# Second attention: query rows made by Pool, denominators inverted in compact form, selection one tile later

## The chip, the cores and the metric

The kernel runs as one program on one core of a Trainium2 chip. The metric is the device time of one execution in microseconds (us). The core has five engines with an instruction queue each: TensorE (PE, matrix products; its weight loads are listed apart as PEld), VectorE (DVE), ScalarE (ACT), GpSimd (POOL) and SyncE (SP, which here only issues transfers). Engines wait for each other by semaphores; a queue is worked off in order, so that an instruction that waits holds all behind it.

## What is computed

A gated layer pair over x of 32 x 64 rows of 256 numbers. Four parts follow each other: a first attention, a feed-forward part, a second attention and a mixture of experts. The change is in the second attention alone:

```python
x = x + jnp.tanh(g_xattn[1]) * _L1_xattn_ref(_layernorm(x, axis=-1), ctx_2048, ctx_2048, L1_xattn_gamma)

def _L1_xattn_ref(q, k, v, gamma):          # q, k, v: 32 x 64 x 256, 8 heads
    qh = q.reshape(B, h, dq, Lq)             # 8 rows of 256 to a head
    kh = k.reshape(B, h, dq, Lk)
    vh = v.reshape(B, h, dv, Lk)
    qk = jnp.einsum('bhdq,bhdl->bhql', qh, kh) * scale
    sm = jax.nn.softmax(qk, axis=-1)
    ret = jnp.einsum('bhql,bhdl->bhdq', sm, vh)
    return gamma * ret.reshape(B, Dv, Lq)
```

## The kernel before

The stage `attention1` (L947 to L1392) works on 16 tiles of 128 rows (two batch entries each); x stays in SBUF as `x_all`. A tile has 16 units (one head of one entry, scores of 256 x 256), 8 pairs of units and 4 quads.

One step of the loop works on several tiles, each at another stage. `step(s)` is written once for every engine, and `run_steps` lays it out for 16 tiles and a lag of 3, two steps to a round of the hardware loop; the first and the last steps are laid out apart. In step s:

- Query rows of tile s+1: x is normalised on ACT into `q_xn` and, rounded, into `q_hi` (`QueryParts.high`, L193, behind the exponentials of unit 5); Pool makes the rest `q_lo` (L199) and stores the three parts to DRAM (L207). SP loads them back in the layout of the score products, as operands `qop` and `kop` (L241, L248), one step later.
- Tile v = s-1: PE makes its scores `a_s` (L1305, buffered twice by pair), DVE their maxima `a_smax` (L1378) and negates them by halves (`a_neg`, L1363); PE turns them (L1229), ACT copies them (`a_neg_t`, L1167), and SP stores them as one more row of the operands (L1070, "half-maxima" below), so that the next product subtracts the maximum. The context is loaded (`a_ctx`, L1088) and turned into the values `a_vt` (L1336, L1207), with a row of ones.
- Tile t = s-2: PE makes the scores again, transposed and less their maxima (`a_st`, L1300, two buffers, by unit); ACT takes their exponentials into `a_prob` (L1188); PE multiplies them with the values by quads into `a_pv` (L1245, one buffer, "products"), and ACT copies each quad to `a_pv_sb` (L1173). With the row of ones, every 32 rows of `a_pv` hold 8 rows of weighted sums and one row of denominators.
- Tile o = s-3: products of its last quad; then PE gathers, by two products with constant matrices, the weighted sums (`sel_out`) and the denominators, spread over their rows (`sel_den`), into `a_misc` (L1260, `selected`, "selections"), behind units 6 and 8. ACT copies both back (`a_back`, L1202, behind the exponentials of unit 9); DVE takes the reciprocals of the denominators in two halves (`a_rden`, L1384, behind the maxima of pairs 5 and 6); Pool multiplies (`a_att`, L1145) and adds to x (L1147). DVE takes the statistics of the new rows a step later (L1389).

On PE, unit u makes the scores of both tiles, two products each; behind every second unit stand products of a quad's half. `spare` (L1275) is work without a use, which keeps PE busy while ACT copies `a_misc`. A unit's `a_st` product waits for the exponentials of the unit two before it. `a_misc` is one buffer for everything that is turned or selected.

At the end of the stage, the turned rows of the next stage's first group are made on PE (L263), ACT and DVE, behind the last step.

Of the kernel before, what the change touches and what calls it, by code (L numbers as in the profile page):

```python
# [13 lines left out]
P = 128  # L14
# [161 lines left out]
class QueryParts:  # L176
# [4 lines left out]
    def __init__(self, sb, sem):  # L181
        self.xn = sb("q_xn", [P, 2, D], F32)
        self.hi, self.lo = sb("q_hi", [P, 2, D], F32R), sb("q_lo", [P, 2, D], F32R)
        self.hi_ready, self.lo_ready = sem("q_hi_ready"), sem("q_lo_ready")
# [759 lines left out]
def attention1(nc, sem, keep, d):  # L944
# [15 lines left out]
    with ExitStack() as ctx:  # L960
        def sb(name, shape, dt):
# [24 lines left out]
        st_done, prob_ready, pv_done, pv_ready = (sem("a1_" + n) for n in ("st_done", "prob_ready", "pv_done", "pv_ready"))  # L986
        vt_done, vt_ready, sel_done, back_ready, rden_ready, att_ready, x_ready, st_ready = (
            sem("a1_" + n) for n in ("vt_done", "vt_ready", "sel_done", "back_ready", "rden_ready", "att_ready", "x_ready", "st_ready"))

# [11 lines left out]
        block = ctx.enter_context(nc.Block())  # L1001
        LAG = 3
        FILL = 18
# [39 lines left out]
        def _(sp):  # L1043
# [28 lines left out]
            def load_operands(t, h):  # L1072
# [28 lines left out]
        def _(pool):  # L1101
            operands.clear(pool, 1)
            pool.memset(wed_raw[:, 1], 0.0)
            pool.memset(vt[:], 0.0).then_inc(vt_cleared, 1)
# [3 lines left out]
            def step(s):  # L1108
                n, l, o = s.plus(-1), s.plus(-2), s.plus(-3)
                m = s.plus(1)  # L1110
                if prepared_here(m):
                    queries.low(pool, m)

                    after(pool, queries.lo_ready, m)
                    for h in range(2):
                        after_dma(pool, op_loaded[h], m.plus(-2), 8)
                if n.inside(TILES):
                    after_dma(pool, we_loaded, n)
                    after_dma(pool, wed_loaded, n, 1 + n.slot)
                if l.inside(TILES):  # L1120

                    after(pool, split_hi, l)
                    for k, (lo, src, hi) in enumerate(low_pieces(l)):
                        if l.slot == 1 and k:
                            op.then_inc(half_split, 1)
                            pool.wait_ge(half_split, l.rnd * 2 + k)
                        op = pool.tensor_tensor(lo, src, raw(hi), ALU.subtract)
                    op.then_inc(split_lo, 1)
                if prepared_here(m):
                    queries.store(pool, d, m)  # L1130
                if n.inside(TILES):

                    for hi, src in high_pieces(n):
# [8 lines left out]
                if o.inside(TILES):  # L1142
# [3 lines left out]
                    after(pool, att_ready, o)  # L1146
                    pool.tensor_tensor(at(x_all, o.n), at(x_all, o.n), att[:], ALU.add).then_inc(x_ready, 1)  # L1147

# [7 lines left out]
        def _(act):  # L1156
# [3 lines left out]
            def step(s):  # L1160
                v, t, o = s.plus(-1), s.plus(-2), s.plus(-3)
                def maxima_copied(w_, h):
# [11 lines left out]

                if s.known and s.n == TILES + LAG - 1:
                    norm.scalar(act, EARLY)
                for u in range(UNITS):
                    j = u // 2
# [34 lines left out]
            act.wait_ge(shared_lo, len(shared))  # L1213
            for dc in range(DC):
                turned.copy(act, FIRST, dc, s_ps[0][:, dc])
            turned.high(act, FIRST)

        @block.tensor
        def _(pe):
            def step(s):  # L1220
                v, t, o = s.plus(-1), s.plus(-2), s.plus(-3)

# [28 lines left out]
                def selected(w_, m):  # L1251
# [19 lines left out]
                def spare(count=2):  # L1271

                    if v.inside(TILES) and t.inside(TILES):
                        for g in range(count):
                            pe.matmul(misc[:, D:2 * D], lhsT=kop[v.slot][:, g % 2, 0:P], rhs=kop[v.slot][:, g % 2], start=True, stop=True)  # L1275

                for u in range(UNITS):
                    j, k = divmod(u, 2)
# [39 lines left out]
                    if u % 2 and u > 3:  # L1318
                        products(t, u // 4 - 1, u % 4 // 2)
                    if u in (6, 8):  # L1320
                        selected(o, u // 2 - 3)
                    if u == 11:
                        def before():
                            after(pe, neg_t_ready, t, 2)
                            after(pe, back_ready, o)
                            spare()
# [11 lines left out]

            run_steps(pe, step, TILES, LAG, 2)
            pe.wait_ge(turned.xn_ready, 1)  # L1340
            pe.wait_ge(smax_ready, TILES * PAIRS)
            for dc in range(DC):
                turned.transpose(pe, first_xn, dc, s_ps[0][:, dc], ident)

        @block.vector
        def _(dve):
# [6 lines left out]
            def step(s):  # L1353
                v, t, o, p = s.plus(-1), s.plus(-2), s.plus(-3), s.plus(-4)

# [9 lines left out]
                negated(t, 1)  # L1365
                if s.known and s.n == TILES + LAG - 1:
                    dve.wait_ge(st_ready, EARLY.stop)
# [5 lines left out]
                for j in range(PAIRS):  # L1373
                    if j == 4:
                        negated(v, 0)
                    if v.inside(TILES):
                        after(dve, s_done, v, PAIRS, j + 1)
                        dve.tensor_reduce(smax[:, v.slot, opposite(2 * j):opposite(2 * j) + 2].rearrange("p u q -> p (u q)"),  # L1378
                                          s_ps[j % 2][:].rearrange("p u (q n) -> p (u q) n", q=2), AX_X, ALU.max).then_inc(smax_ready, 1)
                    if j in (5, 6) and o.inside(TILES):  # L1380
                        cols = slice((j - 5) * P, (j - 4) * P)
                        after(dve, back_ready, o)
                        after(dve, att_ready, o.plus(-1))
                        dve.reciprocal(rden[:, cols], back[:, 1, cols]).then_inc(rden_ready, 1)  # L1384
                    if j == 1 and s.known and s.n == TILES + LAG:
                        turned.low(dve, FIRST)
# [727 lines left out]
```

## Time and profile before

| | before |
|---|---|
| median of 3 runs | 705.66 us (705.35 to 739.73) |
| the profiled execution | 705.66 us, its span 703.9 us |
| PE busy | 623.7 us (89%) |
| DVE busy | 501.7 us (71%) |
| ACT busy | 425.6 us (60%) |
| POOL busy | 283.7 us (40%) |

The span is the time from the first to the last instruction in the profile; 1.8 us lie around it. The second attention stands between 260 and 513.7 us of the span. In the tables of stretches, a column is the busy time of an engine, with the number of its instructions, and behind them come the clock that PE was granted (1.00 is full), the busy share of the DMA engines and what they moved. In the tables of groups, one line is all instructions of one line of the program and one form; "idle" is the time that the engine stood still just ahead of them, with what ended it. In the orders of time, a line is one instruction or several of a kind in a row (x8), from its start, with its length. A matrix product's end overlaps the next one's start, so that starts are compared.

### The profile page before, as it was taken

How to read it: one execution, taken by the hardware profiler on the slowest of the kernel's cores; microseconds unless marked ns; L12 is line 12 of the kernel's file. 1: busy time of each engine (PE TensorE's matmuls, PEld its weight loads, DVE VectorE, ACT ScalarE, POOL GpSimd, SP SyncE). 2: the span in 40 equal slices, each digit the busy share in tenths (PEclk: the TensorE clock that was granted, in tenths of full speed). 3: DMA queues.
4: the chain of work that ended last, by engine and by line, in shares of the span. 5: the costliest groups of instructions: out<-in, count | busy, mean ns of one | idle time of the engine just before them, and what ended most of it. 6: DMA issues, size and time to landing. Idle time of an engine off the chain costs nothing. (4 is left out here: it accounts for less than half of the span.)

```text
span 703.9 us, 16772 instructions
## 1 busy us (share of the span) xinstructions
PE 623.7 (89%) x5077; PEld 466.5 (66%) x5077; DVE 501.7 (71%) x885; ACT 425.6 (60%) x859; POOL 283.7 (40%) x385
## 2 busy tenths in 40 slices
PE   3788879999999848999999999999669889999995
PEld 2676757788888745555544454455368779999885
DVE  3878784788887966688888988897427744444655
ACT  3888863434343524788898889888734235555430
POOL 2456554232223353345434443544144524124254
PEclk9999987999999975999999999999959979999997
DMA  5444459100000034334433443341001335446343
GB/s 158 114 112 123 134 145 309 36 1 1 0 0 10 15 103 143 95 105 129 117 111 109 124 122 110 108 129 42 1 2 37 112 99 187 151 143 186 122 135 121
DMA packets 70369, 70.42 MB, mean 100 GB/s; under 512 B 10420, under 2 KB 66580, under 8 KB 70324
## 3 DMA queue, kind: packets, MB, share of 16 engines
q1 hardware_dynamic: 65092, 55.55, 27.1%
q0 software_dynamic: 5232, 14.29, 6.8%
q8 instruction: 25, 0.41, 0.2%
q14 instruction: 20, 0.16, 0.1%
HBM read 38.22 MB, written 31.33 MB: 99 GB/s over the span
## 5 line engine op out<-in xcount | busy, mean ns | idle before, releaser
L1378 DVE TENSOR_REDUCE a_smax<-a_s 128x4 f32<-128x1024 f32 x128 | 154.0, 1212 | 32.0 <-PE a_s L1305 31.1
L1188 ACT ACTIVATE a_prob<-a_st 128x512 f32<-128x512 f32 x256 | 143.5, 593 | 22.6 <-PE a_st L1300 21.4
L1300 PEld LDWEIGHTS a_st<-qop,kop 25*128 25x128 f32 x512 | 66.2, 185 | 72.6 <-issue 51.3
L1305 PE MATMUL a_s<-kop,qop 24*128 24x256 f32 x512 | 103.9, 338 | 7.4 <-DVE a_smax L1378 5.0
L1300 PE MATMUL a_st<-qop,kop 25*128 25x256 f32 x512 | 105.7, 330 | 2.8 <-ACT a_prob L1188 1.5
L1245 PE MATMUL a_pv<-a_prob,a_vt 128*32 128x256 f32 x1024 | 81.6, 391 | 5.7 <-ACT a_pv_sb L1173 5.7
L806 POOL TENSOR_TENSOR f_hs_lo<-f_kept,f_hs_hi 128x512 fp32r<-128x512 f32 x32 | 41.3, 1318 | 89.1 <-ACT f_hs_hi L756 89.1
L1305 PEld LDWEIGHTS a_s<-kop,qop 24*128 24x128 f32 x512 | 64.9, 190 | 9.8 <-DVE a_smax L1378 6.3
L1823 POOL DMA_INDIRECT sorted_rows<-m_xn,m_slot x32 | 32.9, 1029 | 49.6 <-PE m_gu L126 26.9
L124 PE MATMUL f_bank<-f_xt_hi,w_hi 128*128 128x512 f32 x128 | 51.6, 403 | 1.1 <-DVE w_raw L849 0.6
L125 PE MATMUL f_bank<-f_xt_lo,w_hi 128*128 128x512 f32 x128 | 50.9, 397 | 0.0
L126 PE MATMUL f_bank<-f_xt_hi,w_lo 128*128 128x512 f32 x128 | 50.8, 397 | 0.0
L199 POOL TENSOR_TENSOR q_lo<-q_xn,q_hi 128x256 fp32r<-128x256 f32 x17 | 13.2, 781 | 87.9 <-ACT q_hi L193 87.9
L774 ACT ACTIVATE f_mag<-w_raw 128x512 f32<-128x512 f32 x32 | 20.2, 633 | 45.4 <-DVE w_raw L849 45.4
L124 PE MATMUL f_bank<-wd_hi,f_hs_hi 128*128 128x256 f32 x128 | 37.6, 294 | 6.3 <-POOL f_hs_lo L806 6.2
L1839 POOL DMA_INDIRECT m_xn<-expert_rows,m_slot x16 | 16.6, 1036 | 54.7 <-DMA expert_rows<-turned 39.5
L849 DVE TENSOR_TENSOR w_raw<-f_sg,f_bank 128x512 f32<-128x512 f32 x32 | 21.9, 685 | 22.4 <-ACT f_sg L770 14.3
L125 PE MATMUL f_bank<-wd_lo,f_hs_hi 128*128 128x256 f32 x128 | 37.2, 290 | 0.0
L126 PE MATMUL f_bank<-wd_hi,f_hs_lo 128*128 128x256 f32 x128 | 37.2, 290 | 0.0
L1245 PEld LDWEIGHTS a_pv<-a_prob,a_vt 128*32 128x32 f32 x1024 | 20.6, 108 | 24.8 <-ACT a_pv_sb L1173 7.5
L770 ACT ACTIVATE f_sg<-f_bank 128x512 f32<-128x512 f32 x32 | 18.7, 586 | 27.1 <-PE f_bank L126 27.0
L1384 DVE RECIPROCAL a_rden<-a_back 128x128 f32<-128x128 f32 x32 | 29.7, 935 | 7.4 <-ACT a_back L1202 7.4
(260 smaller groups left out, 1703.1 us busy)
## 6 DMA issues: line engine op xcount, KB each, us to landing
kop<-kop_rows SPq DMA_DIRECT2D x128, 48.0 KB
qop<-qop_rows SPq DMA_DIRECT2D x128, 48.0 KB
sorted_rows<-x_all SPq DMA_DIRECT2D x2, 2944.0 KB, 15.4
expert_rows<-turned SPq DMA_DIRECT2D x46, 128.0 KB
kop_rows<-k_hi SPq DMA_DIRECT2D x32, 128.0 KB, 2.3
qop_rows<-q_hi POOLq DMA_DIRECT2D x30, 128.0 KB, 2.4
qop<-sorted_rows SPq DMA_DIRECT2D x24, 128.0 KB, 2.2
kop<-sorted_rows SPq DMA_DIRECT2D x22, 128.0 KB, 2.3
```

The source lines that it names most:

```text
L124: pe.matmul(out, lhsT=lh, rhs=rh, start=first, stop=False, **kw)
L125: pe.matmul(out, lhsT=lh, rhs=rl, start=False, stop=False, **kw)
L126: return pe.matmul(out, lhsT=ll, rhs=rh, start=False, stop=last, **kw)
L806: pool.tensor_tensor(hs[1][:, j], kept[:, j], raw(hs[0][:, j]), ALU.subtract).then_inc(hs_ready, 1)
L849: dve.tensor_tensor(hid[:, c, j], sg[:, j % 2], u_ps[j % 2][:], ALU.mult).then_inc(hid_ready, 1)
L1188: act.activation(prob[:, u % 8], st_ps[u % 2][:], ACT.Exp, scale=SCALE1).then_inc(prob_ready, 1)
L1245: mm = pe.matmul(pv_ps[v4 * 32:(v4 + 1) * 32, 0:D], lhsT=vt[:, w_.slot, c, u], rhs=prob[:, u % 8, c * D:(c + 1) * D], start=(c == 0), stop ...
L1300: st = pe.matmul(st_ps[u % 2][:, c * D:(c + 1) * D], lhsT=kop[t.slot][strip, u // 4, c * P:(c + 1) * P], rhs=qop[t.slot][strip, u // 4], s ...
L1305: sm = pe.matmul(s_ps[j % 2][:, k, c * D:(c + 1) * D], lhsT=qop[v.slot][strip, w // 4, c * P:(c + 1) * P], rhs=kop[v.slot][strip, w // 4], ...
L1378: dve.tensor_reduce(smax[:, v.slot, opposite(2 * j):opposite(2 * j) + 2].rearrange("p u q -> p (u q)"), s_ps[j % 2][:].rearrange("p u (q n ...
L1384: dve.reciprocal(rden[:, cols], back[:, 1, cols]).then_inc(rden_ready, 1)
L1823: pool.indirect_dma_start(out=d["sorted"][b], out_offset=bass.IndirectOffsetOnAxis(ap=slot[:, k, t:t + 1], axis=0), in_=xn[:, t], in_offse ...
```

## The change

The query rows are made by Pool (three additions and multiplications, `high_on_pool`) and no longer by ACT. The denominators of a tile stay in their four rows of `a_pv_sb`; SP spreads them by a transfer over 128 partitions x 32 (`spread`), DVE takes one reciprocal of 128 x 32 (`a_inverse`), and SP writes the inverses back into the rows of the denominators (`collect`). The two selections follow one tile later (tile p = s-4), both behind unit 5; ACT copies them back behind the exponentials of unit 8; Pool multiplies the two halves of `a_back`. The lag grows from 3 to 4, and the statistics come a step later still. The turned rows of the next stage are made in the last step, ahead of the last tile's selections.

```diff
@@ QueryParts
+    def high_on_pool(self, pool, norm, x_all, s):
+        self.after_store(pool, s.plus(-2))
+        scale, shift = (column(t, s.n).to_broadcast([P, D]) for t in (norm.rstd, norm.shift))
+        scaled = raw(self.lo[:, s.slot])
+        pool.tensor_tensor(scaled, at(x_all, s.n), scale, ALU.mult).then_inc(self.xn_ready, 1)
+        after(pool, self.xn_ready, s.plus(-2))
+        pool.tensor_tensor(self.xn[:, s.slot], scaled, shift, ALU.add)
+        pool.tensor_tensor(self.hi[:, s.slot], scaled, shift, ALU.add).then_inc(self.hi_ready, 1)
@@ attention1
-        rden = sb("a1_rden", [P, D], F32)
+        den = sb("a1_den", [P, UROWS], F32)
+        inverse = sb("a1_inverse", [P, UROWS], F32)
...
-        LAG = 3
+        LAG = 4
+        DRAIN = TILES + 2
@@ sync
+            def den_rows(w_):
+                return pv[D1:P:UROWS, w_.slot].rearrange("p q n -> p (q n)")
+
+            def spread(o):
+                if o.inside(TILES):
+                    after(sp, pv_ready, o, QUADS)
+                    after(sp, inverse_ready, o.plus(-1))
+                    sp.dma_start(den[:], den_rows(o)).then_inc(den_spread[o.slot], 16)
+
+            def collect(o):
+                if o.inside(TILES):
+                    after(sp, inverse_ready, o)
+                    sp.dma_start(den_rows(o), inverse[:]).then_inc(inverse_stored[o.slot], 16)
+
             def step(s):
                 maxima(s.plus(-2), 1)
+                spread(s.plus(-3))
...
                 load_operands(s, 0)
+                collect(s.plus(-3))
                 maxima(s.plus(-1), 0)
@@ gpsimd
             operands.clear(pool, 1)
+            pool.wait_ge(norm.steps, norm.used)
...
                 if prepared_here(m):
+                    queries.high_on_pool(pool, norm, x_all, m)
                     queries.low(pool, m)
...
-                    after(pool, rden_ready, o, 2)
-                    after(pool, x_ready, o.plus(-1))
-                    pool.tensor_tensor(att[:], back[:, 0], rden[:], ALU.mult).then_inc(att_ready, 1)
+                    after(pool, back_ready, p)
+                    after(pool, x_ready, p.plus(-1))
+                    pool.tensor_tensor(att[:], back[:, 0], back[:, 1], ALU.mult).then_inc(att_ready, 1)
@@ scalar
-                    if u == 5 and prepared_here(s.plus(1)):
-                        queries.high(act, norm, x_all, s.plus(1))
...
-                    if u == 9 and o.inside(TILES):
-                        after(act, sel_done, o)
-                        after(act, att_ready, o.plus(-1))
+                    if u == 8 and p.inside(TILES):
+                        after(act, sel_done, p)
+                        after(act, att_ready, p.plus(-1))
@@ tensor, in selected
                     if m == 0:
-                        after(pe, pv_ready, w_, QUADS)
+                        after_dma(pe, inverse_stored, w_)
+                        after(pe, back_ready, w_.plus(-1))
@@ tensor, in step
-                    if u in (6, 8):
-                        selected(o, u // 2 - 3)
+                    if u == 5:
+                        for m in range(2):
+                            selected(p, m)
@@ vector
-                    if j in (5, 6) and o.inside(TILES):
-                        cols = slice((j - 5) * P, (j - 4) * P)
-                        after(dve, back_ready, o)
-                        after(dve, att_ready, o.plus(-1))
-                        dve.reciprocal(rden[:, cols], back[:, 1, cols]).then_inc(rden_ready, 1)
+                    if j == 4 and o.inside(TILES):
+                        after_dma(dve, den_spread, o)
+                        after_dma(dve, inverse_stored, o.plus(-1))
+                        dve.reciprocal(inverse[:], den[:]).then_inc(inverse_ready, 1)
```

The order in which engines get their instructions shows the moves best in the last full step (17), where only the older tile's scores are left on PE. PE before, from the products behind unit 5 (`a_pv`) to those behind unit 11; `a_st` x2 is one unit:

```order
L1245 MATMUL a_pv<-a_prob,a_vt 32x256 x4
L1300 MATMUL a_st<-qop,kop 128x256 x2
L1260 MATMUL a_misc<-a_pv_sb,sel_out 32x256 x4
L1300 MATMUL a_st<-qop,kop 128x256 x2
L1245 MATMUL a_pv<-a_prob,a_vt 32x256 x4
L1300 MATMUL a_st<-qop,kop 128x256 x2
L1260 MATMUL a_misc<-a_pv_sb,sel_den 32x256 x4
L1300 MATMUL a_st<-qop,kop 128x256 x2
L1245 MATMUL a_pv<-a_prob,a_vt 32x256 x4
```

And PE after, the same place:

```order
L1277 MATMUL a_pv<-a_prob,a_vt 32x256 x4
L1293 MATMUL a_misc<-a_pv_sb,sel_out 32x256 x4
L1293 MATMUL a_misc<-a_pv_sb,sel_den 32x256 x4
L1338 MATMUL a_st<-qop,kop 128x256 x4
L1277 MATMUL a_pv<-a_prob,a_vt 32x256 x4
L1338 MATMUL a_st<-qop,kop 128x256 x4
L1277 MATMUL a_pv<-a_prob,a_vt 32x256 x4
```

The two selections have moved ahead of unit 6 and stand in a row, and units 6 to 11 run in three pairs.

ACT before, in the same step, from the exponentials (`a_prob`) of units 4 to 7 on; `a_back` is the copy of the selections:

```order
L1188 ACTIVATE a_prob<-a_st 128x512 x4
L1173 ACTIVATE a_pv_sb<-a_pv 128x256
L1188 ACTIVATE a_prob<-a_st 128x512 x2
L1202 ACTIVATE a_back<-a_misc 128x512
L1188 ACTIVATE a_prob<-a_st 128x512 x2
L1173 ACTIVATE a_pv_sb<-a_pv 128x256
```

ACT after, from the same exponentials:

```order
L1225 ACTIVATE a_prob<-a_st 128x512 x4
L1206 ACTIVATE a_pv_sb<-a_pv 128x256
L1225 ACTIVATE a_prob<-a_st 128x512
L1237 ACTIVATE a_back<-a_misc 128x512
L1225 ACTIVATE a_prob<-a_st 128x512 x3
L1206 ACTIVATE a_pv_sb<-a_pv 128x256
```

The copy back has moved ahead by one unit, from between units 9 and 10 to between units 8 and 9. (The query instructions of the full loop are not among these rows, as tile 18 doesn't exist.)

SP before, from the last operand loads of step 15 over the last half-maxima (`qop<-a_neg_t`) of steps 16 and 17:

```order
L241 DMA kop<-kop_rows 24x2x256
L248 DMA qop<-qop_rows 24x2x256 x4
L81 REGISTER_ALU
L81 COMPARE_AND_BRANCH
L1070 DMA qop<-a_neg_t 4x2x256
L1088 DMA a_ctx<-in_ctx 128x256
L1070 DMA qop<-a_neg_t 4x2x256 x2
```

SP after, steps 16 and 17, with `spread` (`a_den<-a_pv_sb`) and `collect` (`a_pv_sb<-a_inverse`):

```order
L1083 DMA qop<-a_neg_t 4x2x256
L1104 DMA a_den<-a_pv_sb 128x1x32
L1118 DMA a_ctx<-in_ctx 128x256
L1110 DMA a_pv_sb<-a_inverse 4x32x32
L1083 DMA qop<-a_neg_t 4x2x256 x2
L1104 DMA a_den<-a_pv_sb 128x1x32
L1110 DMA a_pv_sb<-a_inverse 4x32x32
```

Spread stands behind a step's first half-maxima and ahead of the context load, collect ahead of the second half-maxima.

## Rows read from the trace of the kernel before

**Rows 1.** Busy time by stretch: us, PE, PEld, DVE, ACT, POOL, clock, DMA share, GB/s

```profile
392.27:406.24 13.97, 13.46 (x158) 6.95 (x156) 12.45 (x14) 12.46 (x27) 5.98 (x10) 1.00 0.42 116
```

**Rows 2.** Order of time, PE, one step: start, us, engine, instruction [idle before]

```profile
396.34 0.38 PE L1300 MATMUL a_st<-qop,kop 25*128 25x256 f32 x1
...
398.34 0.38 PE L1300 MATMUL a_st<-qop,kop 25*128 25x256 f32 x1
...
398.77 0.64 PE L1260 MATMUL a_misc<-a_pv_sb,sel_den 128*32 128x256 f32 x8
399.34 0.38 PE L1300 MATMUL a_st<-qop,kop 25*128 25x256 f32 x1
...
400.53 0.38 PE L1300 MATMUL a_st<-qop,kop 25*128 25x256 f32 x1
...
401.52 0.50 PE L1275 MATMUL a_misc<-kop 128*128 128x256 f32 x2
...
405.70 0.38 PE L1300 MATMUL a_st<-qop,kop 25*128 25x256 f32 x1
```

**Rows 3.** Order of time, ACT, the same step

```profile
399.88 0.60 ACT L1188 ACTIVATE a_prob<-a_st 128x512 f32<-128x512 f32 x1 [0.40 <-PE a_st L1300]
400.37 0.59 ACT L1202 ACTIVATE a_back<-a_misc 128x512 f32<-128x512 f32 x1
```

**Rows 4.** Groups of instructions, ten steps (322.24 to 462.22): busy, mean ns | idle before

```profile
L1378 DVE TENSOR_REDUCE a_smax<-a_s 128x4 f32<-128x1024 f32 x81 | 97.6, 1211 | 13.8 <-PE a_s L1305 13.4
...
L1305 PE MATMUL a_s<-kop,qop 24*128 24x256 f32 x322 | 65.9, 328 | 0.0
...
L1384 DVE RECIPROCAL a_rden<-a_back 128x128 f32<-128x128 f32 x20 | 18.7, 936 | 0.0
```

**Rows 5.** A smaller reciprocal in another stage: count, ns min/median/max, first and last start

```profile
L585 DVE RECIPROCAL rden<-den x16: 203/203/204, 20.0 to 100.4; 128x8 f32<-128x8 f32 x16
```

**Rows 6.** Order of time, step 2, ACT and then PE

```profile
287.07 0.40 ACT L1173 ACTIVATE a_pv_sb<-a_pv 128x256 f32<-128x256 f32 x1
287.34 1.11 ACT L1188 ACTIVATE a_prob<-a_st 128x512 f32<-128x512 f32 x2
...
286.81 0.35 PE L1300 MATMUL a_st<-qop,kop 25*128 25x256 f32 x1 [0.44 <-issue]
```

**Rows 7.** Order of time, all engines, the end of the stage

```profile
503.78 0.36 ACT L1173 ACTIVATE a_pv_sb<-a_pv 128x256 f32<-128x256 f32 x1
...
504.20 0.64 PE L1260 MATMUL a_misc<-a_pv_sb,sel_out 128*32 128x256 f32 x8 [0.72 <-ACT a_pv_sb L1173]
...
504.65 0.61 PE L1260 MATMUL a_misc<-a_pv_sb,sel_den 128*32 128x256 f32 x8
505.33 0.60 ACT L1202 ACTIVATE a_back<-a_misc 128x512 f32<-128x512 f32 x1 [1.19 <-PE a_misc L1260]
...
507.83 0.73 POOL L1145 TENSOR_TENSOR a_att<-a_back,a_rden 128x256 f32<-128x256 f32 x1 [6.08 <-DVE a_rden L1384]
...
513.71 0.20 POOL L1796 MEMSET m_every<- 128x128 bf16 x1 [4.02 <-POOLq L960]
```

**Rows 8.** Order of time, DVE's negations and one of Pool's subtractions

```profile
392.56 0.27 DVE L1363 TENSOR_SCALAR a_neg<-a_smax 128x16 fp32r<-128x16 f32 x1 [0.17 <-DVE a_smax L1378]
...
399.27 0.96 DVE L1363 TENSOR_SCALAR a_neg<-a_smax 128x16 fp32r<-128x16 f32 x1
...
399.27 0.94 POOL L1127 TENSOR_TENSOR we_lo<-we_raw,we_hi 128x352 f32 x1 [0.58 <-POOL q_lo L199]
```

**Rows 9.** Order of time, SP, the same step: the next tile's half-maxima

```profile
402.76 0.56 SPq L1070 DMA_DIRECT2D qop<-a_neg_t  x1
```

**Rows 10.** DMA issues: count, KB each, median us from issue to landing

```profile
a_ctx<-in_ctx SPq DMA_DIRECT2D x16, 128.0 KB, 2.1
...
turned<-in_L_ffn_Ws_down SPq DMA_DIRECT2D x1, 96.0 KB, 4.7
...
m_wr<-in_L_ffn_W_router SPq DMA_DIRECT2D x1, 8.0 KB, 1.8
```

More of the change, by code:

```diff
@@ L183, in __init__ @@
         self.hi, self.lo = sb("q_hi", [P, 2, D], F32R), sb("q_lo", [P, 2, D], F32R)
-        self.hi_ready, self.lo_ready = sem("q_hi_ready"), sem("q_lo_ready")
+        self.hi_ready, self.lo_ready, self.xn_ready = sem("q_hi_ready"), sem("q_lo_ready"), sem("q_xn_ready")
         self.first_written = [sem("q_first_written0"), sem("q_first_written1")]
@@ L986, in attention1 @@
         st_done, prob_ready, pv_done, pv_ready = (sem("a1_" + n) for n in ("st_done", "prob_ready", "pv_done", "pv_ready"))
-        vt_done, vt_ready, sel_done, back_ready, rden_ready, att_ready, x_ready, st_ready = (
-            sem("a1_" + n) for n in ("vt_done", "vt_ready", "sel_done", "back_ready", "rden_ready", "att_ready", "x_ready", "st_ready"))
+        vt_done, vt_ready, sel_done, back_ready, inverse_ready, att_ready, x_ready, st_ready = (
+            sem("a1_" + n) for n in ("vt_done", "vt_ready", "sel_done", "back_ready", "inverse_ready", "att_ready", "x_ready", "st_ready"))
+        den_spread, inverse_stored = [[sem(f"a1_{n}{i}") for i in range(2)] for n in ("den_spread", "inverse_stored")]
         BORROWED = 5
@@ L1108, in step @@
             def step(s):
-                n, l, o = s.plus(-1), s.plus(-2), s.plus(-3)
+                n, l, p = s.plus(-1), s.plus(-2), s.plus(-4)
                 m = s.plus(1)
                 if prepared_here(m):
+                    queries.high_on_pool(pool, norm, x_all, m)
                     queries.low(pool, m)
@@ L1141, in step @@
                         pool.tensor_tensor(lo, src, raw(hi), ALU.subtract).then_inc(shared_lo, 1)
-                if o.inside(TILES):
-                    after(pool, rden_ready, o, 2)
-                    after(pool, x_ready, o.plus(-1))
-                    pool.tensor_tensor(att[:], back[:, 0], rden[:], ALU.mult).then_inc(att_ready, 1)
-                    after(pool, att_ready, o)
-                    pool.tensor_tensor(at(x_all, o.n), at(x_all, o.n), att[:], ALU.add).then_inc(x_ready, 1)
+                if p.inside(TILES):
+                    after(pool, back_ready, p)
+                    after(pool, x_ready, p.plus(-1))
+                    pool.tensor_tensor(att[:], back[:, 0], back[:, 1], ALU.mult).then_inc(att_ready, 1)
+                    after(pool, att_ready, p)
+                    pool.tensor_tensor(at(x_all, p.n), at(x_all, p.n), att[:], ALU.add).then_inc(x_ready, 1)
             run_steps(pool, step, TILES, LAG, 2)
@@ L1160, in step @@
             def step(s):
-                v, t, o = s.plus(-1), s.plus(-2), s.plus(-3)
+                v, t, o, p = s.plus(-1), s.plus(-2), s.plus(-3), s.plus(-4)
                 def maxima_copied(w_, h):
@@ L1173, in weighted @@
                         act.activation(pv[:, w_.slot, q], pv_ps[:, 0:D], ACT.Copy).then_inc(pv_ready, 1)
-                if s.known and s.n == TILES + LAG - 1:
+                if s.known and s.n == DRAIN:
                     norm.scalar(act, EARLY)
+                if s.known and s.n == DRAIN + 1:
+                    for dc in range(DC):
+                        turned.copy(act, FIRST, dc, s_ps[0][:, dc])
+                    turned.high(act, FIRST)
                 for u in range(UNITS):
@@ L1213, in _ @@
             act.wait_ge(shared_lo, len(shared))
-            for dc in range(DC):
-                turned.copy(act, FIRST, dc, s_ps[0][:, dc])
-            turned.high(act, FIRST)
         @block.tensor
@@ L1220, in step @@
             def step(s):
-                v, t, o = s.plus(-1), s.plus(-2), s.plus(-3)
+                v, t, o, p = s.plus(-1), s.plus(-2), s.plus(-3), s.plus(-4)
                 def turn(w_, h, before):
@@ L1275, in spare @@
                             pe.matmul(misc[:, D:2 * D], lhsT=kop[v.slot][:, g % 2, 0:P], rhs=kop[v.slot][:, g % 2], start=True, stop=True)
+                if s.known and s.n == DRAIN + 1:
+                    pe.wait_ge(turned.xn_ready, 1)
+                    pe.wait_ge(smax_ready, TILES * PAIRS)
+                    for dc in range(DC):
+                        turned.transpose(pe, first_xn, dc, s_ps[0][:, dc], ident)
                 for u in range(UNITS):
@@ L1324, in before @@
                             after(pe, neg_t_ready, t, 2)
-                            after(pe, back_ready, o)
+                            after(pe, back_ready, p)
                             spare()
@@ L1339, in _ @@
             run_steps(pe, step, TILES, LAG, 2)
[L1340 to L1343, printed above, removed]
         @block.vector
@@ L1353, in step @@
             def step(s):
-                v, t, o, p = s.plus(-1), s.plus(-2), s.plus(-3), s.plus(-4)
+                v, t, o, p = s.plus(-1), s.plus(-2), s.plus(-3), s.plus(-5)
                 def negated(w_, h):
@@ L1365, in step @@
                 negated(t, 1)
-                if s.known and s.n == TILES + LAG - 1:
+                if s.known and s.n == DRAIN:
                     dve.wait_ge(st_ready, EARLY.stop)
@@ L1379, in step @@
                                           s_ps[j % 2][:].rearrange("p u (q n) -> p (u q) n", q=2), AX_X, ALU.max).then_inc(smax_ready, 1)
-                    if j in (5, 6) and o.inside(TILES):
-                        cols = slice((j - 5) * P, (j - 4) * P)
-                        after(dve, back_ready, o)
-                        after(dve, att_ready, o.plus(-1))
-                        dve.reciprocal(rden[:, cols], back[:, 1, cols]).then_inc(rden_ready, 1)
-                    if j == 1 and s.known and s.n == TILES + LAG:
+                    if j == 4 and o.inside(TILES):
+                        after_dma(dve, den_spread, o)
+                        after_dma(dve, inverse_stored, o.plus(-1))
+                        dve.reciprocal(inverse[:], den[:]).then_inc(inverse_ready, 1)
+                    if j == 1 and s.known and s.n == DRAIN + 1:
                         turned.low(dve, FIRST)
```

## Prediction

> **What bounds the kernel now.** All of the change lies in the second attention, so I read that stage alone. First the table of busy time by stretch, for one step of its loop [rows 1]: in 13.97 us TensorE (PE) is busy 13.46, VectorE (DVE) 12.45, ScalarE (ACT) 12.46 and GpSimd (POOL) 5.98, at full clock. The reader is to see that PE has half a microsecond of slack, the two engines that the change relieves about 1.5 us each, and Pool 8 us. A step is as long as PE's stream of instructions, plus the moments in which PE waits.
>
> Second, the order of time on PE in such a step [rows 2]. A lone score unit takes 0.43 us (398.34 to 398.77), a selection between units 0.57 (398.77 to 399.34), and the next unit comes 1.00 after the last; from unit 6 (396.34) to the spare products behind unit 11 (401.52) it is 5.18 us. Third, ACT beside it [rows 3], for what PE waits on: unit 9 starts at 399.34, its exponentials (exps) at 399.88, so 0.54 later; they take 0.60 and end at 400.48; unit 11, which needs their buffer, starts at 400.53, 0.05 after. ACT can start an instruction some 0.49 after the one before it (399.88, 400.37). So from unit 6 to unit 11 PE and ACT hand work to each other, with two score buffers between them, and the end of the section is set by whichever is later. This is the place that the change rearranges.
>
> **Relief of DVE and ACT.** The two reciprocals of 128x128 take 0.936 us each [rows 4]. A reciprocal of 128x8 took 0.203 [rows 5]; between the two, 120 columns cost 0.733, so 128x32 comes to 0.20 + 24 x 0.0061 = 0.35 us (bounds 0.20 and 0.94). DVE thus loses about 1.5 us a tile, and ACT two instructions (about 0.98 of issue). I cost both at nothing in a full step: DVE's and ACT's work is covered by PE's 13.46 us, and the score products on PE, which wait for the maxima, show no idle time ahead of them in ten steps [rows 4]. If that cover were gone, DVE's saving would be worth 1.5 x 14 = 21 us at most; but PE would have to shrink by as much first, and it keeps every product.
>
> The query work on ACT did cost once: in step 2, where no selection lies between units, PE stands idle 0.44 ahead of unit 8 [rows 6], since exps 6 and 7 start after the two query instructions. That wait goes: **-0.4**, bounds 0 and -0.5.
>
> On Pool the three new instructions are of the size of its other 128x256 ones, about 0.73 each, so some 2.2 us and their hand-overs a tile; with 5.98 of 13.97 that is about 8.2. They need only the free slot, not an exp, and begin once the last tile's update is done; the stores of the query rows, and the transfers that read them, should not come later than now. Cost nothing; the cover is Pool's idle 5.8 us.
>
> **The moved selection.** Two selections now stand in a row with the products behind unit 5. In a row, and with no score unit between, such a group takes 0.45 (504.20 to 504.65) [rows 7]: 0.90 for both, where they cost 1.14 apart. Units 6 and 7 then run as a pair, as 8 and 9, and 10 and 11 do. I count from unit 6. Units of a pair 0.19 apart (unit 10 at 399.34 + 1.00 = 400.34, unit 11 at 400.53; bounds 0 and 0.43), last unit 0.43, products 0.57, so a pair with its products is 1.19 if nothing waits. Exp 6 at 0.53, exp 7 at 1.02, ending 1.62; copy of the products at 1.50 and exp 8 0.27 behind it, as in step 2 (287.07, 287.34) [rows 6], so 1.77. The copy of the selections back comes now after exp 8 rather than exp 9: 2.25, exp 9 at 2.73, ending 3.33. On PE, unit 8 starts at 1.19, unit 9 waits for exp 7 until 1.67, products at 2.10, unit 10 at 2.67, unit 11 waits for exp 9 until 3.38, products 3.81, spare 4.38. With the 0.90 that is 5.28 against 5.18: +0.10. What PE saves by fewer lone units, it gives back waiting for ACT, late by the copy back between exps 8 and 9. There are 14 full steps (4 to 17): **+1.4**. Bounds: if ACT never holds PE, 0.90 + 3 x 1.19 = 4.47, so -0.71 a step, -9.9; if the selections keep their 0.57 each, 5.52, so +0.34, +4.8. I take the middle because each of its waits follows from a duration in a row.
>
> Step 3, a step like that of [rows 2], loses its selections and copy back to step 4. Without the copy exp 9 starts at 2.26, unit 11 at 2.91 and the spare at 3.91: 5.18 - 3.91 gives **-1.3**, once.
>
> **The two transfers.** In the loop they have time. Spread is issued behind the half-maxima of the older tile and its reciprocal stands after the fifth maximum: the negation at 399.27 lasts until 400.23 [rows 8], a maximum is 1.21 [rows 4], the inverse 0.35, so 401.79. Ahead of spread's own wait on SP nothing waits longer than now; behind it are the context load and the next operands. Collect waits for the inverse on SP, and behind it stand the half-maxima of the next tile, now issued at 402.76 [rows 9]. The next step's first unit starts at 405.70 [rows 2] and needs them landed; with 2.1 us, as a context load takes [rows 10], they must be issued by 403.60, and collect, at some 0.56 of issue, by 403.04. That leaves 1.25 us. Cost nothing in the loop; without that margin every microsecond is 14.
>
> At the end nothing covers them. Now the last copy ends at 504.14 (503.78 + 0.36), the selection starts at 504.20, the copy back 1.13 later at 505.33, the last update's product at 507.83, and the next stage's first instruction follows at 513.71, 4.02 after Pool's last [rows 7]. After: 504.20, spread 2.1, inverse 0.35, collect 2.1, with 0.06 for each of three hand-overs, 508.93; copy back at 510.06, its 0.60 and 0.07 more, product at 510.73: **+2.9**. The other work of the tail (the turned copies) lies beside it. Bounds: both transfers at 1.8 (the shortest comparable landing), +2.3; both at 4.7 (the slowest nearby, 96 KB), +8.1 [rows 10].
>
> **Sum.** +1.4 - 1.3 - 0.4 + 2.9 = +2.6. The profiled execution took 705.66, which is the median of the runs shown, so 708.3.
>
> **Rivals.** *Faster: PE's own saving counts.* If exps keep up, the section is 4.47 and the sum 705.66 - 9.9 - 1.3 - 0.4 + 2.9 = 697.0; if only unit 11 is not late, 4.81, -0.37 x 14 = -5.2, giving 701.7. For it: ACT loses 0.98 us of issue just ahead of exp 6, and lone groups cost 0.57 against 0.45 in a row [rows 2, 7]. Against it: the copy back must stand somewhere among the exps. The Trainium skill's page "TensorEngine Tiling (Array Packing)", under Tiling Modes, Key Properties, says that changing the tiling mode drains the TensorE; by that rule fewer alternations are a gain by themselves, and the trace agrees as far as 0.57 against 0.45 goes.
>
> *Slower: collect holds SP.* If the inverse is ready at 404.1 instead of 401.79 (spread late, or DVE behind), the half-maxima are issued at 404.66, land at 406.76 and the first unit is 1.06 late in 14 steps: +14.8 and the other terms' +2.6 give 723. It decides from 403.04 on. Against it: spread follows the half-maxima whose negation stands at 392.56 [rows 8] and has until 401.4 to land, where it needs 2.1 and a few hand-overs.
>
> *Slower: Pool's new work blocks DVE's short instructions.* The negation took 0.96 where it started in the same instant as one of Pool's subtractions, and 0.27 elsewhere [rows 8]. If three more Pool instructions a tile make one more negation late by 0.69, and it is the one PE waits for, +9.7: 718.0. Against it: the half-maxima have 0.84 us to spare (405.70 less 402.76 and 2.1). The Trainium skill's page "SBUF — State Buffer", under "SBUF: two separate sides", calls the port pair of DVE and GpSimd an exclusive lock for a whole instruction; this is the rule that speaks against moving work to Pool, and the 0.96 agrees with it.
>
> *The relief reaches nothing.* This is my forecast itself: two engines are relieved, and the step stays PE's and the exps'.
>
> **Chances.** Forecast, about 702 to 713: 0.62. Faster by PE's saving: 0.18, most of it between 697 and 702. Collect late: 0.08. Pool against DVE: 0.08. Anything else: 0.04. A measurement of this kernel can tell about 2%, 14.1 us, from no change, so below 691.5 is faster and above 719.8 slower. Only the full saving with more beside it is faster: 0.05. Most of the collect rival is slower: 0.07. The rest, 0.88, is the same. The range for 8 in 10 leaves out the ends of these rivals: 698.0 to 715.0.
>
> **What would show it.** In the profile after: (1) the two selections in a row, 0.9 us, behind unit 5's products; (2) from unit 6 to the spare some 4.4 us, with unit 11 behind exp 9 and idle time on PE named after the exps; if it is under 4 us there, the faster rival holds; (3) one short reciprocal a tile near 0.35 us, and DVE about 11 us busy a step in a step that is still about 14.0; (4) SP's half-maxima issued before 403.6 in terms of this step, or the collect rival holds; (5) negations of 0.27 or 0.96, and how many; (6) the last product on Pool about 2.9 us later after the last copy. I am wrong if steps are shorter than 13.6 or longer than 14.4 us, or if the tail grows by much more than 3 us.

## The result and the profile after

| | before | after |
|---|---|---|
| median of 12 runs each | 723.29 us | 739.42 us (725.73 to 767.09) |
| ratio, after to before | | 1.034, 95% interval 1.030 to 1.039 |
| the profiled execution | 705.66 us | 728.83 us |

The kernel before, too, runs at a lower mean clock in more than half of its executions (44 of 72 measured, 722 to 815 us instead of 704 to 709), of which no trace was kept; the ratio, and all comparisons below, stand against the others.

The kernel is slower by 3.4%, where 708.3 and "the same" were forecast. The page of the profile after, engines' busy time and granted clock in 40 slices (tenths):

```profile
PE 639.7 (88%) x5077; PEld 471.7 (65%) x5077; DVE 474.8 (65%) x869; ACT 413.1 (57%) x829; POOL 308.4 (42%) x430
...
PEclk9999979999999858959999959686867999999998
```

DVE has lost 27 us of work and ACT 12, as meant, but the clock is no longer 9 throughout the loop (slices 16 to 28, counted from 0; all 9 before). The table of stretches, columns as in [rows 1]; the first two lines are whole steps, the next four are two steps cut where the clock changed, the last lies in a later step:

```profile
338.45:352.58 14.13, 13.19 (x160) 7.07 (x156) 10.60 (x13) 11.63 (x26) 7.90 (x13) 1.00 0.41 118
352.58:366.55 13.97, 13.26 (x160) 7.04 (x156) 10.67 (x13) 11.55 (x25) 8.12 (x14) 1.00 0.43 117
408.78:417.70 8.92, 8.50 (x105) 4.45 (x102) 7.39 (x10) 7.52 (x16) 4.72 (x9) 1.00 0.43 119
417.70:424.90 7.20, 7.20 (x52) 3.79 (x56) 3.26 (x4) 3.77 (x8) 3.38 (x6) 0.50 0.30 87
424.90:434.80 9.90, 9.90 (x80) 4.34 (x76) 5.09 (x5) 5.30 (x11) 3.99 (x7) 0.50 0.29 87
434.80:443.04 8.24, 7.40 (x88) 3.92 (x88) 5.60 (x8) 7.04 (x16) 3.94 (x6) 1.00 0.34 93
...
486.00:503.00 17.00, 17.00 (x128) 8.17 (x124) 8.20 (x9) 8.78 (x19) 3.70 (x6) 0.50 0.26 71
```

At full clock, two steps take 14.13 + 13.97 = 28.10 us, 0.05 a step more than the 14.0 of before. Where the clock goes to 0.50, the lower of its two levels (1.2 GHz), two steps take 8.92 + 7.20 + 9.90 + 8.24 = 34.26: 6.2 us more. It falls four times in the loop, each time for 17 us: about 25 us. This is the loss of the profiled execution, one of the shorter ones; the median lies 10.6 us higher.

What PE did: the order of time in a step at full clock, the answer to [rows 2].

```profile
355.49 0.64 PE L1277 MATMUL a_pv<-a_prob,a_vt 128*32 128x256 f32 x8
355.94 0.61 PE L1293 MATMUL a_misc<-a_pv_sb,sel_out 128*32 128x256 f32 x8
356.38 0.61 PE L1293 MATMUL a_misc<-a_pv_sb,sel_den 128*32 128x256 f32 x8
356.92 0.38 PE L1338 MATMUL a_st<-qop,kop 25*128 25x256 f32 x1
...
358.18 0.38 PE L1338 MATMUL a_st<-qop,kop 25*128 25x256 f32 x1 [0.17 <-ACT a_prob L1225]
...
358.60 0.38 PE L1338 MATMUL a_st<-qop,kop 25*128 25x256 f32 x1
...
360.34 0.38 PE L1338 MATMUL a_st<-qop,kop 25*128 25x256 f32 x1 [0.25 <-ACT a_prob L1225]
...
361.34 0.50 PE L1308 MATMUL a_misc<-kop 128*128 128x256 f32 x2
```

The products and the two selections stand in a row, 0.45 and 0.44 us apart, and the units in pairs. Counted from unit 6, unit 9 starts at 1.68 us (forecast 1.67, behind exponential 7), unit 11 at 3.42 behind exponential 9 (forecast 3.38; PE is idle for 0.25), the spare products at 4.42 (forecast 4.38). Only the 0.17 us that PE waits ahead of unit 8, for exponential 6, were not in the forecast. And the same place four steps later, when the clock falls:

```profile
416.54 0.38 PE L1338 MATMUL a_st<-qop,kop 25*128 25x256 f32 x1 [0.25 <-ACT a_prob L1225]
...
416.98 0.64 PE L1277 MATMUL a_pv<-a_prob,a_vt 128*32 128x256 f32 x8
417.54 0.66 PE L1308 MATMUL a_misc<-kop 128*128 128x256 f32 x2
418.00 0.63 PE L1261 MATMUL a_misc<-ident,a_neg 128*8 128x128 f32 x2
```

Unit 11, behind its wait, and its products still run at full clock; the spare products (0.66 instead of 0.50) and what follows (0.63 instead of 0.38) do not. All four falls stand at this place, just behind the stretch from unit 6 to unit 11, 8.3 to 8.9 us after a step's first maximum.

The other steps of the forecast. The new reciprocal and the tail, in the order of time (compare [rows 7]):

```profile
526.34 0.38 ACT L1206 ACTIVATE a_pv_sb<-a_pv 128x256 f32<-128x256 f32 x1 [0.52 <-PE a_pv L1277]
...
526.75 0.55 SPq L1104 DMA_DIRECT2D a_den<-a_pv_sb  x1
...
528.81 0.35 DVE L1418 RECIPROCAL a_inverse<-a_den 128x32 f32<-128x32 f32 x1 [0.77 <-DMA a_den<-a_pv_sb]
...
529.19 0.54 SPq L1110 DMA_DIRECT2D a_pv_sb<-a_inverse  x1
...
531.20 0.16 PEld L1293 LDWEIGHTS a_misc<-a_pv_sb,sel_out 128*32 128x32 f32 x8 [2.58 <-DMA a_pv_sb<-a_inverse]
...
533.01 0.72 POOL L1178 TENSOR_TENSOR a_att<-a_back 128x256 f32<-128x256 f32 x1 [3.21 <-ACT a_back L1237]
```

The reciprocal takes 0.35 us, as worked out; spread takes 2.06 to where it starts, collect 2.01 to the selection. From the end of the last copy (526.72) to Pool's product it is 6.29 us, where it was 3.69 (504.14 to 507.83): +2.6 for a forecast of 2.9. In the loop, SP issues collect and then the half-maxima:

```profile
361.15 0.58 SPq L1110 DMA_DIRECT2D a_pv_sb<-a_inverse  x1
362.50 0.55 SPq L1083 DMA_DIRECT2D qop<-a_neg_t  x1
```

The next step's first unit starts at 365.44, so the half-maxima are issued 2.94 us ahead of it, exactly as before (402.76 and 405.70 [rows 2, 9]): collect does not delay them. The negations, 0.27 and 0.96 us before [rows 8], are now all short (line L1398, ns of one, min/median/max):

```profile
L1398 DVE TENSOR_SCALAR a_neg<-a_smax x32: 174/175/324, 264.7 to 511.4; 128x16 fp32r<-128x16 f32 x32
```

### The profile page after: what moved, and what is told of

It is laid out like the page before. It is cut to its first block and busy times, and to the rows that moved or that the text cites. A ratio compares the mean times of both kernels' runs of the same rounds, so it can differ in the third digit from the quotient of the medians.

```text
span 727.1 us, 16827 instructions
## 1 busy us (share of the span) xinstructions
PE 639.7 (88%) x5077; PEld 471.7 (65%) x5077; DVE 474.8 (65%) x869; ACT 413.1 (57%) x829; POOL 308.4 (42%) x430
## 5 line engine op out<-in xcount | busy, mean ns | idle before, releaser
L1413 DVE TENSOR_REDUCE a_smax<-a_s 128x4 f32<-128x1024 f32 x128 | 156.0, 1222 | 80.0 <-PE a_s L1343 79.2
L1338 PEld LDWEIGHTS a_st<-qop,kop 25*128 25x128 f32 x512 | 68.5, 210 | 82.1 <-issue 54.5
L1338 PE MATMUL a_st<-qop,kop 25*128 25x256 f32 x512 | 109.3, 364 | 8.3 <-ACT a_prob L1225 7.3
L1343 PE MATMUL a_s<-kop,qop 24*128 24x256 f32 x512 | 108.0, 371 | 7.2 <-DVE a_smax L1413 4.8
L1277 PE MATMUL a_pv<-a_prob,a_vt 128*32 128x256 f32 x1024 | 93.9, 444 | 4.5 <-ACT a_pv_sb L1206 4.4
L1343 PEld LDWEIGHTS a_s<-kop,qop 24*128 24x128 f32 x512 | 67.5, 214 | 9.6 <-DVE a_smax L1413 6.2
L1160 POOL TENSOR_TENSOR we_lo<-we_raw,we_hi 128x176 f32 (+3 forms) x24 | 16.4, 685 | 94.4 <-DMA qop<-qop_rows 88.9
L124 PE MATMUL m_gu<-we_hi,turned_hi 128*128 x92 | 32.3, 351 | 1.1 <-issue 1.1
```

The source lines that it names most:

```text
L124: pe.matmul(out, lhsT=lh, rhs=rh, start=first, stop=False, **kw)
L1277: mm = pe.matmul(pv_ps[v4 * 32:(v4 + 1) * 32, 0:D], lhsT=vt[:, w_.slot, c, u], rhs=prob[:, u % 8, c * D:(c + 1) * D], start=(c == 0), stop ...
L1338: st = pe.matmul(st_ps[u % 2][:, c * D:(c + 1) * D], lhsT=kop[t.slot][strip, u // 4, c * P:(c + 1) * P], rhs=qop[t.slot][strip, u // 4], s ...
L1343: sm = pe.matmul(s_ps[j % 2][:, k, c * D:(c + 1) * D], lhsT=qop[v.slot][strip, w // 4, c * P:(c + 1) * P], rhs=kop[v.slot][strip, w // 4], ...
```

## The experiments

First theory (W): the clock falls because PE waits twice more in a step for exponentials, 0.17 + 0.25 us. Rival (O): the work put on Pool, DVE and the queues costs. Four kernels were to tell them apart.

**Selections apart again, in the changed kernel.**

```diff
-                    if u == 5:
-                        for m in range(2):
-                            selected(p, m)
+                    if u in (6, 8):
+                        selected(p, u // 2 - 3)
...
-                    if u == 8 and p.inside(TILES):
+                    if u == 9 and p.inside(TILES):
```

> The changed kernel with one thing undone: the two selections stand apart again, behind units 6 and 8, and the copy back behind exponential 9 (still one tile later, with inverses in their rows, query rows on Pool, two transfers). Theory W (the clock falls because PE now waits for exponentials twice a step in the rearranged section, 0.17 + 0.25 us): the waits are gone, the granted clock stays 1.0 through the loop, steps of 14.0 us, 705.7 + 2.6 or some 708 us. Rival O (work put elsewhere, on Pool, on DVE or in the two transfers, is what costs): as the changed kernel, about 729 us, with steps of 16 to 18 us at half clock.

710.69 us (708.19 to 713.77), ratio 1.008 [1.003, 1.013]. Stretches and ACT's order of time:

```profile
391.65:406.14 14.49, 13.84 (x160) 7.12 (x156) 10.60 (x14) 11.75 (x26) 7.94 (x13) 1.00 0.40 115
```

```profile
412.82 0.38 ACT L1206 ACTIVATE a_pv_sb<-a_pv 128x256 f32<-128x256 f32 x1 [1.01 <-PE a_misc L1293]
```

The clock is 1.00 throughout the loop, so O is ruled out: all other parts of the change are still there. The 0.4 us a step are another thing: the copy of the first quad waits 1.01 us for the second selection, since tile p has the same slot of `a_pv_sb` as tile t.

**Selections in a row, in the kernel before.** The reverse: `selected(o, m)` for both m behind unit 5, and the copy back at `u == 8`.

> The kernel before with one thing changed: both selections (of the same tile as before) stand in a row behind unit 5, and the copy back behind exponential 8; query rows stay on ACT, the two large reciprocals on DVE. Theory W: PE waits for exponentials behind the query work, more than in the changed kernel (about 1 us a step), the clock falls in the loop, 725 us or more. Rival O: nothing was put elsewhere, so the clock holds; 14 steps longer by the waits alone, 0.1 to 0.9 us each, so 707 to 718 us.

752.34 us (742.15 to 759.80), ratio 1.058 [1.032, 1.084]; one step of full clock and one of the many others:

```profile
341.78:355.85 14.07, 13.12 (x160) 7.05 (x156) 11.94 (x15) 12.51 (x28) 6.12 (x10) 1.00 0.39 117
...
386.17:404.28 18.11, 17.43 (x164) 8.26 (x158) 12.10 (x13) 13.22 (x28) 6.38 (x11) 0.73 0.30 88
```

This one move makes the loss, and more of it. At full clock a step would be 14.07 us.

**Small fillers.** In the changed kernel, ahead of units 8 and 11:

```diff
+                    if u in (8, 11) and t.inside(TILES) and v.inside(TILES):
+                        ...
+                        pe.matmul(s_ps[j % 2][:, k, 0:D], lhsT=qop[v.slot][strip, w // 4, 0:P],
+                                  rhs=kop[v.slot][strip, w // 4], start=True, stop=True, tile_position=(w % 4 * UROWS, 0))
```

> The changed kernel with two more score products a step on PE, which write again what the score products write anyway (same result), one ahead of unit 8 and one ahead of unit 11, about 0.2 us each, just where PE waits for exponentials 6 and 9. Theory W: the work fills the waits, the clock stays 1.0 through the loop, steps of 14.0 to 14.2 us, 707 to 711 us. Rival O, and the rival that the order of selections in a row is what matters: as the changed kernel or 0.4 us a step slower, 729 to 736 us.

733.59 us (726.30 to 738.75), ratio 1.043 [1.030, 1.055].

```profile
323.21:341.27 18.06, 17.36 (x166) 8.25 (x160) 10.69 (x13) 12.17 (x25) 8.14 (x14) 0.73 0.31 90
410.28:424.40 14.12, 13.36 (x162) 7.23 (x158) 10.59 (x13) 11.62 (x26) 7.89 (x13) 1.00 0.40 118
```

The fillers cost nothing at full clock (14.12) and PE is busier, and still the clock falls. This speaks against W but does not refute it, as only the wait ahead of unit 8 is filled. The other small filler ran beside unit 10, and the wait ahead of unit 11 is left:

```profile
418.17 0.38 PE L1346 MATMUL a_st<-qop,kop 25*128 25x256 f32 x1 [0.24 <-ACT a_prob L1225]
```

**One spare product fewer, in the kernel before** (`def spare(count=1)`).

> The kernel before with one thing changed: one spare product instead of two at each of its three places in a step (their results are not used). Theory W: PE stands still where the products were (about 0.17 us at three places, 0.5 us a step), as long as after the change, so the clock falls in the loop: 720 us or more. Rival O: nothing else has changed, the clock holds, and steps are equal or up to 0.5 us shorter: 697 to 706 us.

780.59 us (747.02 to 813.15).

```profile
338.74:360.44 21.70, 21.70 (x157) 9.51 (x155) 12.20 (x13) 13.01 (x26) 6.38 (x11) 0.50 0.26 77
437.80:451.66 13.86, 13.48 (x157) 6.90 (x157) 12.68 (x14) 12.64 (x27) 6.16 (x11) 1.00 0.41 119
```

Hardly a new wait stands here (0.5 us for exponentials in six steps of full clock), and in such steps PE's busy share (13.48 of 13.86) is no lower than before. The clock fell in step 2 (at 286.2 us), ahead of the full steps, stayed low for 133 us with PE busy without a gap, and was then full to the end of the loop. Waits do not explain this: PE's only idle moment between the clock's last rise and this fall, 0.43 us, stands in the kernel before too (0.44 [rows 6]), and PE does not wait at all while the clock stays low. What was taken away are products on the whole array (128 rows). New theory (A): whole-array work counts; rival (R): the row of three groups of 32 columns.

**Selections apart but early** (`u in (4, 6)`), **three spare products** (`count=3`), both in the changed kernel:

> The changed kernel with the two selections apart but early: behind units 4 and 6 (copy back behind exponential 8, as in the changed kernel), so that no three groups of 32 columns stand in a row and the copy of the first quad waits for no selection. The selections apart behind units 6 and 8 kept full clock but took 14.4 us a step, as that copy waited. Theory R (the row of products and two selections, with few score units between, is what lets the clock fall): the clock stays 1.0, steps 14.0 us, 705 to 709 us. Rival P (any kernel in which units 8 to 11 run in pairs and wait for exponentials loses the clock): falls as in the changed kernel, 725 us or more.

813.90 us (757.34 to 825.05).

```profile
346.47:369.62 23.15, 23.08 (x160) 10.67 (x158) 10.74 (x13) 12.45 (x25) 7.92 (x13) 0.50 0.26 73
```

> The changed kernel with three spare products at each of their three places in a step instead of two (whole-array products, results not used), so about 0.5 us more work on PE a step, outside the rearranged section. Theory A (what keeps the clock is the amount of whole-array work in a step; with one product fewer the kernel before lost the clock): the clock stays 1.0, steps 14.2 to 14.5 us, 708 to 716 us. Theory R (the row in the rearranged section decides): falls remain, 730 to 740 us.

730.81 us (722.00 to 738.20), ratio 1.037 [1.021, 1.054]; its clock fell twice in the profiled loop. The first rules out R: no row, and the worst of all, with PE busy 23.08 of 23.15 us at the low clock to the end of the loop. The second rules out A as an amount over the step: with more of this work the clock still falls. What is left is the place.

**Whole-array fillers,** at the places of the small ones:

```diff
+                        pe.matmul(s_ps[j % 2][:, k, 0:D], lhsT=kop[v.slot][:, 0, 0:P], rhs=kop[v.slot][:, 0], start=True, stop=True)
```

> The changed kernel with the two fillers ahead of units 8 and 11 again, this time as whole-array products (128 rows by 128 columns, overwritten right after, 0.17 us each) instead of products of 24 rows, which did not hold the clock (726 to 739 us). Theory A (whole-array work counts): the clock stays 1.0, 707 to 711 us. Theory R, or that fillers don't count: 726 to 739 us again.

708.10 us (706.59 to 710.00 in ten runs), ratio 1.002 [0.999, 1.006]. The two fillers in PE's order of time, and a step:

```profile
397.50 0.38 PE L1323 MATMUL a_s<-kop 128*128 128x256 f32 x1
...
399.59 0.38 PE L1323 MATMUL a_s<-kop 128*128 128x256 f32 x1
```

```profile
363.76:377.96 14.20, 13.68 (x162) 7.43 (x158) 10.59 (x13) 11.69 (x26) 7.88 (x13) 1.00 0.41 118
```

Same places and same count as the small fillers: with 128 rows the clock holds, with 24 it doesn't. But the waits differ too, as no wait is left here ahead of unit 11. The fairer comparison is one whole-array filler, ahead of unit 8 only, which leaves that wait as the small fillers do, and longer:

> The changed kernel with one whole-array filler a step, ahead of unit 8 only (0.17 us, in place of PE's first wait there); with a second one ahead of unit 11 the clock held, 707 to 710 us. Theory S: between the two, either full clock at about 707 us or fewer falls than without, 715 to 725 us. Rival P (it is the wait ahead of unit 11, the last before the fall, that must be filled): as the changed kernel, 726 us or more.

```profile
329.19 0.38 PE L1342 MATMUL a_st<-qop,kop 25*128 25x256 f32 x1 [0.31 <-ACT a_prob L1225]
```

721.07 us (712.41 to 735.82 in ten runs), with three falls of 14 us in its profile. Six of the ten lie below the shortest run with two small fillers (726.30). This speaks for the rows, beside the waits; how much of the full recovery is owed to the filled wait ahead of unit 11 is not shown.

**Query rows on Pool alone, in the kernel before.**

> The kernel before with one part of the change alone: the query rows made by Pool; selections, reciprocals and lag as before. Theories R and A: PE's order is that of before, so the clock holds as in the kernel before, 704 to 707 us in undisturbed runs. Rival O (Pool's new work costs by itself): 715 us or more.

703.62 us (702.21 to 707.01 in ten runs), ratio 0.997 [0.994, 0.999]. This part of the change costs nothing. All ten have a mean clock of 0.94 to 0.95.

Theory S: what matters is the work on all 128 rows in the stretch from unit 6 to unit 11; the selections are such work, and the change took them out of it. On the kernel with query rows on Pool, both selections in a row, first behind unit 5 (copy back behind exponential 8), then behind unit 7 (copy back behind exponential 9):

> The kernel before with query rows on Pool (which alone held the clock, 702 to 707 us), and both selections in a row behind unit 5, copy back behind exponential 8; no transfers, no later tile, large reciprocals. Theory S (the clock is kept by work that fills all 128 rows of the array in the stretch from unit 6 to unit 11; selections moved ahead of it thin it out): the clock falls in the loop as in the changed kernel, 720 to 740 us. Rival T (the transfers, the later tile and the longer drain of the loop have a part in it): the clock holds, steps 14.05 us, 703 to 708 us.

756.56 us (741.97 to 757.92).

```profile
351.34:371.97 20.63, 20.12 (x160) 9.67 (x158) 12.20 (x14) 11.92 (x25) 8.00 (x14) 0.58 0.27 78
```

> The same kernel with both selections in a row behind unit 7 instead, copy back behind exponential 9: still one row, but inside the stretch from unit 6 to unit 11. Theory S: the clock holds, steps 13.9 to 14.2 us, 702 to 710 us. Theory R (three groups of 32 columns in a row are what lets it fall, wherever they stand): falls, 720 us or more.

702.31 us (701.30 to 703.11), where the kernel before took 704 to 709.

```profile
394.44 0.64 PE L1255 MATMUL a_pv<-a_prob,a_vt 128*32 128x256 f32 x8
394.89 0.61 PE L1270 MATMUL a_misc<-a_pv_sb,sel_out 128*32 128x256 f32 x8
395.32 0.61 PE L1270 MATMUL a_misc<-a_pv_sb,sel_den 128*32 128x256 f32 x8
395.87 0.38 PE L1310 MATMUL a_st<-qop,kop 25*128 25x256 f32 x1
...
397.13 0.38 PE L1310 MATMUL a_st<-qop,kop 25*128 25x256 f32 x1 [0.18 <-ACT a_prob L1200]
```

```profile
390.06:403.81 13.75, 13.05 (x160) 7.05 (x156) 12.06 (x14) 11.60 (x26) 7.88 (x14) 1.00 0.41 119
```

The same row one pair later, and the clock holds, though unit 10 waits for an exponential (0.18). The falls need neither the transfers nor the later tile (first kernel), and the row as such does not bring them (second). With its pairs the second takes 13.75 us a step, the shortest of all versions beside the next one.

**The row behind unit 7 in the kernel before,** query rows on ACT:

> The kernel before with one thing changed: both selections in a row behind unit 7, where with query rows on Pool they held the clock at 13.77 us a step (701 to 703 us). Query rows stay on ACT. Theory S (the place of the selections decides, inside the stretch from unit 6 to unit 11): the clock holds, steps 13.8 to 14.0 us, 702 to 706 us. Rival Q (it was ACT's relief from the query rows that let the row behind unit 7 work; with two more instructions ahead of exponential 6, PE waits longer): falls in the loop, 715 us or more.

707.33 us (702.02 to 712.32), ratio 1.003 [0.999, 1.007]. Its profile (703.43 us) has full clock through the loop and steps of the same length. Six of its twelve runs take 708.8 to 712.3 us at a mean clock of 0.92 to 0.93 (the others 0.94), so some clock is still lost with query rows on ACT.

## Why the prediction was wrong

- **The step that failed** is the first one, "at full clock", which the sum took over from before: "PE's stream of instructions, plus the moments in which PE waits" gives a step's length only at a given clock. I weighed the moved selection by what PE and ACT make each other wait and never asked what it does to the clock, though the stage's granted clock stood in [rows 1]. For the move, the sum had +1.4 and at most +4.8; through the clock it cost about 25 us, and steps of 16 to 18 us came where more than 14.4 was to show the forecast wrong. No rival had it either.
- **The moved selection at full clock: right.** +0.05 a step measured for +0.10, the section 4.42 for 4.38, with both waits where they were placed. Step 3 takes 13.21 us for 14.50 (-1.3, as forecast), and the idle 0.44 of step 2 is gone.
- **The sum at full clock: near, in part by luck.** With the clock held by fillers, which cost under 0.1 us a step, the kernel takes 708.1 us, for 708.3. But in its profiled execution (707.83) the stage, from the first maximum to the next stage's first instruction, takes 256.2 us for 250.5 before, +5.7 and not +2.6; the clock is low from 499.5 to 506.3 us, in the drain, where before it is full. The rest of the program, which the change leaves alone, happens to be 3.5 us shorter.
- **The transfers: mechanism right, size near.** +2.6 for +2.9 at the end; nothing in the loop.
- **Relief of DVE and ACT at nothing: right.** DVE is busy 10.6 us a step instead of 12.45, and the full-clock step is no shorter. Pool's new instructions took 0.61 us each for 0.73.
- **The rivals.** Neither slower one came: the half-maxima are issued as far ahead of the next step as before, and the negations are shorter. The exclusive lock that the Trainium skill's page "SBUF — State Buffer" tells of under "SBUF: two separate sides" agrees with before's 0.96 us; after, no negation takes more than 0.32. The faster rival failed on the waits that spoke against it.

The Trainium skill's page "TensorE: Matmul & The Clock Gate", under "A second HAM failure mode: psum-queue depth-cycling", lays a swing of the clock between its two levels, in another kernel, to many short idle moments of PE between groups of products. In this case's runs such moments do not suffice: the row behind unit 7 waits 2.0 us for exponentials in ten steps, where the kernel before waits 0.2, and its clock holds. That they have no part is not shown.

What is shown is that the moved selections make the clock fall: undone alone, the loss goes, and done alone in the kernel before, it comes. What stays open is why. The place of whole-array work decides in the kernels that move or add it late; but the kernel with fewer spare products lost the clock with that stretch untouched, and early selections that stand apart (813.90) do worse than an early row (739.42), which theory S does not say. Nor is it known why query rows on Pool steady the clock of the kernel before (0.94 or more in ten runs of ten).

## What to carry to other kernels

On a stage where PE is the bound, read the granted clock as a term of its own, and ask of every move on PE what it leaves behind: a stretch with few whole-array products may cost more than the move saves in waits. Undo the move alone and look at the clock by stretch before explaining a loss by waits. Work without a use can be what holds the clock (one spare product fewer cost 41 us or more), so try whole-array products where the stream has few of them.

## What was not expected of the hardware

- In two kernels, PE busy almost without a gap did not bring the clock back: 23.08 of 23.15 us busy at 0.50, for some 300 us (selections early), and 133 us in the kernel with fewer spare products.
- Two fillers a step on 128 rows are worth 25 us an execution (708.10 against 733.59) over the same number on 24 rows, of which one left its wait unfilled.
- The loss comes in pieces: in the kernel after, each fall in the loop lasts 17 us at half clock and costs 6.2.
